# Order of the experts' matmuls, the conv units and the s2c products in a fused conv and mixture-of-experts layer

## The edit

TensorE's order changes, and nothing else; the instructions and their numbers are the same. In a unit of the middle passes the order was forward(u), first, second, inverse(u-2), first, second; it becomes forward(u), first, first, second, second, inverse(u-2). In the last pass first and second layers alternated one by one and now alternate two by two. The pieces of s2c are issued two at a time, when the second of the two is due.

```diff
--- before.py
+++ after.py
@@ -822,9 +822,10 @@
                     if n == 3:
                         pe.wait_ge(*at("xf_at", f, 3, 1))
                     if n >= 3:
-                        while ready < len(SPIKES) and SPIKE_SLOT[ready] + 2 <= n:
+                        while ready + 2 <= len(SPIKES) and SPIKE_SLOT[ready + 1] + 2 <= n:
                             s2c(f, *SPIKES[ready])
-                            ready += 1
+                            s2c(f, *SPIKES[ready + 1])
+                            ready += 2
                     for what, t in after_slot(n):
                         if a < NQ and what in ("turn0", "turn1"):
                             turn_xn(a, t, int(what[4]))
@@ -904,24 +905,25 @@
                         pe.wait_ge(*at("gates_ev", f))
                     for u in range(8):
                         forward(a, h, u)
-                        first_layer(f, 16 * h + 2 * u)
+                        for n in range(2 * u, 2 * u + 2):
+                            first_layer(f, 16 * h + n)
                         if u:
-                            second_layer(f, 16 * h + 2 * u - 2)
+                            for n in range(2 * u - 2, 2 * u):
+                                second_layer(f, 16 * h + n)
                         if u >= 2:
                             inverse(a, h, u - 2)
-                        first_layer(f, 16 * h + 2 * u + 1)
-                        if u:
-                            second_layer(f, 16 * h + 2 * u - 1)
                     second_layer(f, 16 * h + 14)
                     second_layer(f, 16 * h + 15)
                 elif f >= 0:
                     if h == 0:
                         pe.wait_ge(*at("gates_ev", f))
-                    for n in range(18):
-                        if n < 16:
-                            first_layer(f, 16 * h + n)
-                        if n >= 2:
-                            second_layer(f, 16 * h + n - 2)
+                    for u in range(9):
+                        if u < 8:
+                            for n in range(2 * u, 2 * u + 2):
+                                first_layer(f, 16 * h + n)
+                        if u:
+                            for n in range(2 * u - 2, 2 * u):
+                                second_layer(f, 16 * h + n)
             if a < NQ:
                 for n, (g, pr) in enumerate(out_order()):
                     waits = ()
```

## The computation

```python
# attention part, per sequence of T = 2048 rows, D = 1024
xn = layernorm(x) ; xn = layernorm(xn) * gamma + beta
v, x1, x2 = split(xn @ W_in + b_in)                  # 1024 -> 3 x 1024
y = v
for k, xi in ((k0, x1), (k1, x2)):                   # causal convs of 128 taps over the rows
    y = fft_conv(y, k) * xi
x = x + layernorm(layernorm(x) + y @ W_out + b_out)
# ffn part
u = layernorm(x)
spikes = sigmoid(u @ enc_W + enc_b)                  # 1024 -> 2048
cont = spikes @ s2c_W + s2c_b                        # 2048 -> 64   (s2c)
gates = top2_softmax(tanh(cont @ rW1 + rb1) @ rW2 + rb2)          # 8 experts
h = relu(einsum('nm,emh->enh', cont, We1) + be1)     # first layer:  64 -> 1024, per expert
o = einsum('enh,ehm->enm', h, We2) + be2             # second layer: 1024 -> 64, per expert
spikes2 = sigmoid(einsum('enm,ne->nm', o, gates) @ c2s_W + c2s_b) # 64 -> 2048
x = x + layernorm(layernorm(sigmoid(spikes2 @ dec_W + dec_b)) * ln_g + ln_b)
```

## The kernel as it stood

| | |
|---|---|
| time, median of 3 runs | 2406.92 us (2404.38 to 2438.07) |
| profiled execution: its own time | 2426.2 us |
| profiled execution: span of the slowest core | 2424.6 us (eight cores: 2381.8 to 2424.6) |
| TensorE (PE) busy, of the span | 2274.2 us, 94% |
| VectorE / ScalarE / GpSimd busy | 752.1 / 487.7 / 700.1 us (31 / 20 / 29%) |
| chain that ended last: TensorE's share | 80% |
| mean granted TensorE clock, eight cores | 0.966 to 0.982 |

### Its profile

The page is one execution under the profiler, slowest core; times in us unless marked ns, Lnnn a source line. Parts: engine busy times, 40 slices in busy tenths (PEclk is TensorE's granted clock), DMA queues, the critical chain, the costliest instruction groups (busy, mean ns, idle before and its releaser), DMA issues.

```text
span 2424.6 us, 28094 instructions; the slowest of 8 cores (2381.8 to 2424.6 us)
## 1 busy us (share of the span) xinstructions
PE 2274.2 (94%) x9928; PEld 1657.6 (68%) x9928; DVE 752.1 (31%) x1254; ACT 487.7 (20%) x777; POOL 700.1 (29%) x560
## 2 busy tenths in 40 slices
PE   6999778999999999999999999999999999998895
PEld 5877567776383688878385578878466578873384
DVE  2444552112314441232423441222332442121005
ACT  1000013300202220440201230341211231134500
POOL 3245922311505340230513430130422622120111
PEclk9999889978899999999999999999999999999897
DMA  8768668754153546565254365555334256452242
GB/s 164 226 189 236 217 189 263 214 186 148 57 161 105 173 154 195 165 157 163 72 153 135 104 200 182 165 165 161 95 112 137 98 182 189 147 158 66 74 155 62
DMA packets 238695, 374.11 MB, mean 154 GB/s; under 512 B 53552, under 2 KB 178240, under 8 KB 238560
## 3 DMA queue, kind: packets, MB, share of 16 engines
q1 hardware_dynamic: 209216, 309.96, 41.7%
q10 hardware_dynamic: 24720, 47.59, 6.0%
q0 software_dynamic: 4624, 14.77, 3.4%
HBM read 315.58 MB, written 56.69 MB: 154 GB/s over the span
## 4 chain that ended last, share of the span: by engine, by line
PE 80%; DVE 5%; DMA 4%; POOL 3%; POOLq 2%; ACT 2%; issue 2%; DVEq 1%; ACTq 1%; SPq 0%
PE pb L598 34%; PE pb L593 19%; PE pb L753 5%; PE pb L739 5%; PE pb L624 2%; PE pb L707 2%; PE pb L708 2%; PE pb L620 1%; DMA s_g<-L_ffn_enc_W 1%; PE pb L773 1%; PE pb L720 1%; PE pb L662 1%; PE pb L724 1%; PE pb L721 1%; POOLq L1620 1%
## 5 line engine op out<-in xcount | busy, mean ns | idle before, releaser
L598 PE MATMUL pb<-s_ring,s_m 128*128 128x256 f32 x3136 | 702.1, 386 | 5.8 <-DMA s_ring<-L_attn_W_in 4.0
L598 PEld LDWEIGHTS pb<-s_ring,s_m 128*128 128x128 f32 x3136 | 603.8, 194 | 99.2 <-issue 15.7
L593 PE MATMUL pb<-s_r,s_ring 128*128 128x256 f32 x1792 | 406.7, 384 | 7.7 <-ACT s_abc L1402 3.7
L593 PEld LDWEIGHTS pb<-s_r,s_ring 128*128 128x128 f32 x1792 | 338.0, 192 | 67.7 <-issue 23.8
L1428 ACT ACTIVATE s_hb<-pb,s_be 128x512 f32<-128x512 f32 x256 | 161.4, 685 | 685.2 <-PE pb L739 685.1
L1629 POOL TENSOR_TENSOR s_cv<-s_cv 128x512 f32<-128x512 f32 x64 | 83.9, 1311 | 642.3 <-DVE s_cv L1073 642.3
L1619 POOL TENSOR_TENSOR s_st<-s_st,s_half 128x1 f32<-128x1 f32 (+1 forms) x72 | 51.6, 717 | 667.3 <-DVE s_st L1018 667.3
L598 PE MATMUL pb<-s_ring,s_r 128*128 128x256 f32 x896 | 204.2, 385 | 2.1 <-DVE s_r L1132 2.1
L598 PEld LDWEIGHTS pb<-s_ring,s_r 128*128 128x128 f32 x896 | 168.6, 191 | 46.2 <-issue 24.5
L593 PE MATMUL pb<-s_m,s_ring 128*128 128x256 f32 x672 | 153.7, 389 | 6.4 <-DVE s_abc L986 6.4
L593 PEld LDWEIGHTS pb<-s_m,s_ring 128*128 128x128 f32 x672 | 130.8, 195 | 27.3 <-issue 8.7
(11 more groups left out here) (163 smaller groups left out, 2231.9 us busy)
## 6 DMA issues: line engine op xcount, KB each, us to landing
s_ring<-tw SPq DMA_DIRECT2D x232, 512.0 KB, 3.9
s_ring<-L_attn_W_in SPq DMA_DIRECT2D x78, 512.0 KB, 6.0
s_ring<-L_ffn_enc_W SPq DMA_DIRECT2D x48, 512.0 KB, 4.0
s_ring<-L_ffn_dec_W SPq DMA_DIRECT2D x48, 512.0 KB, 3.9
s_ring<-L_ffn_We SPq DMA_DIRECT2D x32, 512.0 KB, 4.0
s_cv<-x SPq DMA_DIRECT2D x28, 512.0 KB, 7.8
s_ring<-L_attn_W_out SPq DMA_DIRECT2D x24, 512.0 KB, 5.2
s_u<-x SPq DMA_DIRECT2D x20, 512.0 KB, 4.9
```

Of the source, the lines that this page charges most:

```text
L593: mm = pe.matmul(bank[:, c * 256:(c + 1) * 256], w[:, kc * 256 + c * 128:kc * 256 + c * 128 + 128], a[:, ka * 256:(ka + 1) * 256], start=f ...
L598: mm = pe.matmul(bank[:, c * 256:(c + 1) * 256], a[:, ka * 256 + c * 128:ka * 256 + c * 128 + 128], w[:, kc * 256:(kc + 1) * 256], start=f ...
```

## On the chip

New time over old: 0.9874, so faster.

| | before | after |
|---|---|---|
| time, median | 2405.65 us | 2380.53 us |
| ratio of the undisturbed runs | | 0.9874, 95% interval 0.9827 to 0.9921 |
| profiled execution: span of the slowest core | 2424.6 us | 2378.0 us |
| spans of the eight cores | 2381.8 to 2424.6 us | 2350.8 to 2378.0 us |

The account below looks back on a forecast made before the run. The prediction took TensorE as the bound where the change acts: 17 us from the middle passes, 5 less about 1 from the last pass and 5 from s2c make 26 of 2407 us, giving 2381 us, 8 times in 10 between 2364 and 2399.

Parts of the forecast that it names:

- TensorE is the bound there, and nothing else waits: In the middle passes TensorE runs without a gap; Relu, multiplications, gate and GpSimd's sums have slack as units shorten to 7.6 us.
- 0.355 us for each unit, since transforms gain nothing next to each other: Each middle-pass unit loses one change behind a first layer (0.20 us) and one behind a second (0.155); adjacent transforms save nothing.
- Eight such units in a stage: In the middle passes, 3 passes x 2 halves x 8 units make 48 units at 0.355 us each, 17 us.
- 4 us in the last pass: In the last pass about 14 pairs give 5 us, less about 1 us for two first layers waiting for Relus per half.
- 5 us from s2c, 0.15 to 0.22 for each of 28 pairs: Two s2c pieces together take 1.08 us against 1.30 alone, some overlapping neighbours; 28 pairs save 5 us.
- The other side, an inverse next to a forward transform that makes VectorE wait: In middle passes, gate and multiplications queue on VectorE; 48 waits of about 0.7 us cost 34 us, giving 2415 us.

## Afterwards

### Why the time came out as predicted, and which terms did not

**The main cause.** Where the change acts, TensorE has no gap, and it pays for every change of the way its array is divided. In a unit of a middle pass the eight matmuls (four of the transforms, two first and two second layers) cost 0.858 us each without changes, 6.86 us; the unit took 7.97 us with six changes and takes 7.42 with three, 0.185 us for each change. Counted over a stage (the convs and experts of one half of a middle pass, eight units), 43 changes became 25, and the stage went from 60.36 to 57.06 us: 18 x 0.183. With first layers that use the whole array, so that going from a transform to them is no change, the untouched order took 57.75 us for a stage; so it is the division that costs, not other operands. The price goes by the kind that is entered: in the kernel after, two first layers with a change on either side take 1.92 us from start to start (734.54 to 736.46) and two second layers 1.87 (736.46 to 738.33); with 0.858 us for each layer taken off, that makes about 0.20 us for a change into a first layer or a transform and 0.15 into a second layer. With these two prices the changes that the new order saves in a stage add up to 3.3 us, as measured. The weight loads show where it arises: within one kind the next weights are loaded 0.24 us after the load before has ended, under the running matmul; at a change they come 0.76 to 0.81 us after it, with the first matmul of the new kind:

```profile
733.16 0.19 PEld L708 LDWEIGHTS pb<-s_u,s_cons 128*128 128x128 f32 x1 [0.24 <-issue]
733.59 0.19 PEld L708 LDWEIGHTS pb<-s_u,s_cons 128*128 128x128 f32 x1 [0.24 <-issue]
734.54 0.30 PEld L739 LDWEIGHTS pb<-s_cont,s_ring 64*128 64x128 f32 x4 [0.76 <-issue]
...
736.46 0.20 PEld L753 LDWEIGHTS pb<-s_hb,s_ring 128*64 128x64 f32 x4 [0.76 <-issue]
```

(weight loads of the kernel after: a change of kind ahead of 734.54 and of 736.46, none between the first two). The Trainium skill's page "TensorEngine Tiling (Array Packing)", section "Key Properties", says that a change of tiling mode, not just of the tile, drains TensorE. This trace agrees: at a change the next weights are not loaded under the running matmul, and the change costs 0.15 to 0.20 us in fp32.

**TensorE is the bound there, and nothing else waits.** Right within the units: no row of one has a wait, before or after, and the saving per stage is the same wherever the clock was whole. Elsewhere it was not quite so: the wait of an inverse for VectorE behind a stage grew from 1.7 to 1.9 us in two passes, and the one of a transposition for ScalarE among the s2c pieces from 0.81 to 1.74 us.

**0.355 us for each unit, since transforms gain nothing next to each other.** This step was wrong. A transform's matmuls start 0.96 us apart behind an expert layer and 0.86 behind another transform; the prediction had compared transforms that all stood next to a layer. The trace of before held the other case: in the first pass, which has no experts, two matmuls of a transform between products of the whole array start 0.86 us apart (core 2, 128.27 and 129.12 us). A unit gained 0.55 us. With the inverse moved next to the forward transform and the layers left one by one, the stage fell from 60.36 to 59.53 us, where this step allowed nothing.

**Eight such units in a stage.** Also wrong, the other way: the first unit has no second layer and no inverse, the second no inverse, and at the end of the stage the old order already had three second layers in a row. The changes saved are 18 and not 24. The two errors nearly cancel, which is luck: 17 us predicted for the six stages, 19.8 measured.

**4 us in the last pass.** Borne out: 1.9 and 2.4 us were measured in its halves, 4.3 together. The prediction took off 1 us because two first layers wait for Relus at the start of each half. In the second half the second of them cost 0.3 us; in the first half TensorE has a new wait of 0.4 to 0.6 us there on six of the eight cores. Together that is a little under the 1 us.

**5 us from s2c, 0.15 to 0.22 for each of 28 pairs.** The sum was about right and the terms were not. With the s2c pieces alone issued by twos the last pass gained 2.44 us for its seven pairs, 0.35 each, twice a change of kind, where the prediction had counted the pieces' own rows and not the products before and behind them; but the third of the five passes gained 1.03 us, for the most part because the transposition of the next tile waits for ScalarE there: its wait grew from 0.81 to 1.74 us, and a piece that had run ahead of it now runs behind. With 1.03 us in the three passes that have such a transposition (the first of them could not be compared, its clock and waits differ from core to core) the sum is 5.5 us.

**The sum.** 19.8 + 4.3 + 5.5 = 29.6 us, but for the first half of the last pass at full clock. The longer wait for VectorE behind two stages takes 0.4 us of it. Some is given back to the clock, which the prediction left out: between the stages the two longest waits of TensorE are followed on some cores by 3.4 us at half the clock, 4 times on the eight cores before and 17 times after, 1.7 us each, about 2.8 us more for a core on average. That leaves 26 us, beside 25 us between the medians and 19 to 42 us by the interval of the ratio. That the predicted time was only 0.5 us off is luck: the terms were off by up to 3 us each and the interval is 23 us wide.

**The other side, an inverse next to a forward transform that makes VectorE wait.** It did not happen: the rows of the units have no such wait, and VectorE is busy for 25.8 of the 57.06 us of a stage.

### What to carry to other kernels

On a TensorE that is the bound, count the changes between whole-array, row-divided and column-divided matmuls in its order and put the same kind next to each other; each change saved was worth 0.18 us here on average, 0.15 into the second layers and 0.20 into the others. Count them over the real sequence, with its first and last units, and compare each matmul's start distance behind its own kind with that behind another; a length that is the same everywhere may hold the cost everywhere. Work that stood in front of a wait hides it, so moving such work gives back what the pairing gained.

### What the runs showed of the hardware that was not expected

The granted clock fell to half (1.2 GHz) behind waits of some 2 us that barely differ between the kernels. Behind the stage of convs and experts an inverse waits for a gate on VectorE in two of the passes, 1.7 us before and 1.9 after. The clock fell behind it in none of 16 cases (eight cores, two passes) before, and in 5 of 16 after. Some 70 us later a transposition waits for ScalarE, 1.9 to 2.1 us in both kernels; there the clock fell in 4 of 16 cases before and in 12 of 16 after, so the length of the wait alone does not decide it. Behind the wait of some 1.7 us of the transposition among the s2c pieces after the change it fell in none of 16 cases. Timeline and windows of core 0 after:

```profile
1336.86 0.46 PE L724 MATMUL pb<-s_cons,s_cv 128*128 128x128 f32 x2 [1.93 <-DVE s_r L1087]
1337.16 0.39 PE L726 MATMUL pb<-s_cons,s_cv 128*128 128x128 f32 x2
...
1338.12 0.64 PE L726 MATMUL pb<-s_cons,s_cv 128*128 128x128 f32 x2
```

```profile
1326.00:1338.00 12.00, 10.07 (x60) 8.93 (x59) 10.17 (x4) 0.10 (x1) 8.05 (x5) 1.00 0.57 175
1338.00:1341.40 3.40, 3.40 (x13) 3.04 (x13) 1.54 (x2) 0.00 (x0) 0.00 (x0) 0.50 0.02 5
1341.40:1360.00 18.60, 18.60 (x84) 14.85 (x85) 5.40 (x7) 3.13 (x4) 0.00 (x0) 1.00 0.35 113
```

In this case the fall comes about a microsecond after the engine is busy again (1338.00, behind 1336.86), and the same matmuls then take 0.64 instead of 0.39 us. Why the falls are more frequent after the change was not tried.
